# A ternary weight pass in half-size pieces, with six load slots and a float32 store from the POOL queue

## The chip, the cores and the metric

One Trainium2 chip, eight cores, each running the same program on its own batch element (weights are the same for all). The metric is device time in microseconds of the slowest core. The engines are TensorE (PE), VectorE (DVE), ScalarE (ACT), GpSimd (POOL) and SyncE (SP, which here only issues DMA transfers); each runs its own queue in order, and they meet through semaphores.

## What is computed

A two-layer "sandwich" network over x of shape (8, 2048, 1024). The change touches the ternary weights of the feed-forward block of layer 0:

```python
def _ternary(w):
    scale = jnp.maximum(jnp.mean(jnp.abs(w)), 1e-08)
    w_t = jnp.clip(jnp.round(w / scale), -1.0, 1.0)
    return w + jax.lax.stop_gradient(w_t - w)
h = jnp.einsum('bsd,fd->bsf', x, _ternary(W1)) + b1     # W1 (4096, 1024)
h = jax.nn.gelu(h, approximate=False)
out = jnp.einsum('bsf,df->bsd', h, _ternary(W2)) + b2   # W2 (1024, 4096)
# order of the blocks, each with layernorms and a residual:
# layer 0 causal attention -> layer 0 ffn (above) -> layer 1 attention -> layer 1 ffn
```

Every core needs the mean of |W| over each of the two 16 MB matrices, and then each element compared with plus and minus half that mean, which gives -1, 0 or 1.

## The kernel before

The kernel works stage by stage on the 2048 rows of its batch element, with barriers between the stages. First a layernorm of x and the product with W_qkv (to some 460 us), then the convolved values C_tm (to 547 us), then the attention of layer 0 in 16 iterations, one for each block of 128 rows (L721 to L841). After it come the layernorm in front of the feed-forward block, the feed-forward block itself (L930 on, which reads the ternary weights from the scratch tensors w1t_sc and w2t_sc), and layer 1.

An attention iteration i does, in this order on each queue: DVE copies the scores out of PSUM (L728), POOL masks the diagonal block (L735), DVE takes the row maximum (L744), ACT takes Exp (L750); PE computes the scores of i+1 (L710) and then the transposes of P (L771); DVE copies them (L780), makes the diagonal correction (L788, L799), PE multiplies with C_tm (L816, L820), DVE copies the result out (L836) and takes layernorm statistics (`LNB.stats`, in which POOL squares at L208).

The ternary work on W1 and W2 is cut into steps, a list `b0_steps` of closures. Each iteration takes 5 steps from the list (2 in iteration 0) and emits their instructions between the scores of i+1 and the transposes (L759 to L761), so on ACT they stand behind Exp of i and on DVE between the row maximum of i and the first copy L780 of i. There are 65:

- 32 steps of pass 1 (`mk_pass1`): SP loads 128 x 2048 float32 (1 MB) into one of the two slots of `tw` (L555), ACT takes Abs with a sum per row into `asums` (L563). The load of a slot waits until Abs has used it.
- 1 step `tau_step`: the sums are reduced and turned into the thresholds `taus`.
- 32 steps of pass 2 (`mk_pass2`): SP loads the same 1 MB again (L637), DVE makes `thr` (L645, tensor_scalar) and `wtb` (L652, scalar_tensor_tensor, bfloat16), and SP stores `wtb` to w1t_sc or w2t_sc (L661). `thr` and `wtb` are one buffer each. Loads and stores are issued by SP in the order of the steps.

After the loop any steps left are emitted, and the statistics of the 16 blocks are finished.

Of the kernel before, what the change touches and what calls it, by code (L numbers as in the profile page):

```python
# [20 lines left out]
REG1 = 40960  # L21
# [292 lines left out]
def build(debug=(), phases="ABCD"):  # L314
# [7 lines left out]
    out = nc.dram_tensor("out", [T, D], F32, kind="ExternalOutput").ap()  # L322
# [4 lines left out]
    kb = KB(nc, ctx)  # L327
# [6 lines left out]
    sm = kb.sbuf("sm", [128, 16], F32)  # L334
# [179 lines left out]
    if "B" in phases:  # L514
        NW = 4096 * D
        reg1_free = qkv_done
        asums = kb.sbuf("asums", [128, 32], F32)
# [20 lines left out]
        ps_sc = ps_b0  # L538
        batches = []
        for b in range(16):  # L540
            batches.append((W1r[:, 2 * b:2 * b + 2, :], b))
        for b in range(16):
            c, h = b // 2, b % 2
            batches.append((W2r[:, c:c + 1, h * 2048:(h + 1) * 2048], 16 + b))
        b0_state.update(red_tok={0: None, 1: None}, st_tok=None, vthr_tok=None)

        def mk_pass1(src_ap, col):
            def step():
                slot = col % 2
                twa = tw[:, slot * 2048:(slot + 1) * 2048]  # L550

                def _(sync, w=b0_state["red_tok"][slot], ds=dts[slot],
                      w2=(reg1_free if col < 2 else None)):
                    wait(sync, w, w2)
                    ds.inc(sync.dma_start(out=twa.rearrange("p (c d) -> p c d",  # L555
                                                            c=src_ap.shape[1]),
                                          in_=src_ap))
                kb.q(_)
                ltok = dts[slot].tok()

                def _(s, ltok=ltok, pv=b0_state["red_tok"][1 - slot]):
# [4 lines left out]
                b0_state["red_tok"][slot] = cs.tok()  # L566
            return step

        def tau_step():
            red_all = cs.tok()  # L570
            for m, (c0, c1) in enumerate(((0, 16), (16, 32))):
                def _(v, m=m, c0=c0, c1=c1, w=red_all):
                    wait(v, w)
                    cv.inc(v.tensor_reduce(sm[:, 9 + m:10 + m], asums[:, c0:c1],
                                           AX.X, ALU.add))
                kb.v(_)
            tsum_tok = cv.tok()

            def _(t, w=tsum_tok, w2=vof):
                wait(t, w, w2)  # L580
                t.matmul(ps_sc[0:1, 0:1], sm[:, 9:10], ones_c[:], start=True, stop=True)
                ct.inc(t.matmul(ps_sc[0:1, 1:2], sm[:, 10:11], ones_c[:],
                                start=True, stop=True))
            kb.t(_)
            ttot = ct.tok()

            def _(v, w=ttot):
                wait(v, w)
                cv.inc(v.tensor_scalar_mul(tot_sb[0:1, 0:2], ps_sc[0:1, 0:2], 1.0 / NW))
            kb.v(_)  # L590
            vv1 = cv.tok()

# [25 lines left out]
            kb.v(_)  # L618
            b0_state["tau_tok"] = cv.tok()

        W1s = w1t_sc.rearrange("(c p) d -> p c d", p=128)
        W2s = w2t_sc.rearrange("(c p) d -> p c d", p=128)

        def mk_pass2(src_ap, col):
            def step():
                m = 0 if col < 16 else 1
                slot = col % 2
                twa = tw[:, slot * 2048:(slot + 1) * 2048]
                if col < 16:
                    dst = W1s[:, 2 * col:2 * col + 2, :]  # L630
                else:
                    c, h = (col - 16) // 2, (col - 16) % 2
                    dst = W2s[:, c:c + 1, h * 2048:(h + 1) * 2048]

                def _(sync, w=b0_state["red_tok"][slot], ds=dts[slot]):
                    wait(sync, w)
                    ds.inc(sync.dma_start(out=twa.rearrange("p (c d) -> p c d",  # L637
                                                            c=src_ap.shape[1]),
                                          in_=src_ap))
                kb.q(_)  # L640
                ltok = dts[slot].tok()
# [6 lines left out]
                th1 = cv.tok()  # L648
# [6 lines left out]
                vthr = cv.tok()  # L655
                b0_state["vthr_tok"] = vthr
                b0_state["red_tok"][slot] = vthr

                def _(sync, dst=dst, w=vthr):
                    wait(sync, w)  # L660
# [3 lines left out]
                kb.q(_)  # L664
                b0_state["st_tok"] = dst_sem.tok()
            return step

        for src_ap, col in batches[:32]:
            b0_steps.append(mk_pass1(src_ap, col))
        b0_steps.append(tau_step)  # L670
        for src_ap, col in batches:
            b0_steps.append(mk_pass2(src_ap, col))


    def outln_ap(i):
        return bass.AP(q_fm, 128 * i, [[q_fm.shape[1], 128], [T, ND], [1, 128]])

    with ExitStack() as pha:
# [42 lines left out]
        for i in range(NT):  # L721
# [1662 lines left out]
```

How the kernel before makes its waits and increments, by code:

```python
    def inc(self, ins, n=None):  # L67
        n = self.step if n is None else n
        ins.then_inc(self.h, n)
        self.val += n
        return (self.h, self.val)
# [5 lines left out]
def wait(eng, *toks):  # L77
    for tk in toks:
        if tk is None:
            continue
        h, v = tk
        if v > 0:
            eng.wait_ge(h, v)
```

## Time and profile before

| | |
|---|---|
| Two runs | 5993.47 and 6022.48 us, median 6007.98 us |
| Profiled execution | 5992.68 us, its slowest core (core 3) has a span of 5991.1 us |
| Spans of the eight cores | 5939.5 to 5991.1 us |
| Granted TensorE clock, mean of the span | 0.70 of full speed on every core |
| Attention of layer 0 with the ternary steps | about 547 to 1240 us of the span |
| Pass 1 of the ternary steps | first load at 547.0 us, last Abs at 701.3 us |
| Pass 2 of the ternary steps | first threshold at 709.9 us, last store issued at 1150.6 us |

Starts are counted from the first instruction of the span. In a row of the timeline the text in square brackets is the time for which the engine sat idle before the instruction, and what ended that idle time. A row with SPq is the issue of a DMA by SP; its duration is that of the issue, not of the transfer.

### The profile page before, as it was taken

Reading aid. Unit: us, or ns where it says so; the run is one execution under the profiler, and the core shown is the slowest. Engines: PE = TensorE matmul, PEld = TensorE weight load, DVE = VectorE, ACT = ScalarE, POOL = GpSimd, SP = SyncE. Lnnn points to the kernel's source line nnn. Section 1 sums busy time; section 2 is a strip of 40 time slices with the busy share of each in tenths; the row PEclk is TensorE's granted clock in tenths of the full one; section 3 lists DMA queues with packets and bytes.
Section 4 is the critical chain, followed back from the end, with each engine's and each line's share of the span. In section 5 each row is a group of like instructions: output and inputs, shape, how many; then the busy total and the mean of one; then the engine's idle time right before and its main releaser. Section 6 shows DMA issues by size and latency. Waiting matters only on the chain.

```text
span 5991.1 us, 41540 instructions; the slowest of 8 cores (5939.5 to 5991.1 us)
## 1 busy us (share of the span) xinstructions
PE 2868.1 (48%) x11532; PEld 1136.3 (19%) x11532; DVE 1916.7 (32%) x4762; ACT 854.7 (14%) x828; POOL 335.0 (6%) x234
## 2 busy tenths in 40 slices
PE   0672322305656565631542021663342198988970
PEld 0221111102111111100210020221112033333330
DVE  4225444362000000004455642333335222222234
ACT  0002500002031312120000000001100222223220
POOL 2000000020000000002012300000010000000001
PEclk9995665656666666655665555775575599999995
DMA  1212533212444344430000004000000311111103
GB/s 28 28 14 70 199 110 105 77 56 49 87 78 83 78 84 83 81 60 0 1 28 29 0 1 42 0 0 0 14 0 1 57 29 29 29 29 29 29 4 109
DMA packets 494200, 274.39 MB, mean 46 GB/s; under 512 B 439680, under 2 KB 447904, under 8 KB 489888
## 3 DMA queue, kind: packets, MB, share of 16 engines
q1 hardware_dynamic: 438784, 218.18, 14.6%
q0 software_dynamic: 55200, 53.56, 5.9%
q8 instruction: 108, 1.77, 0.1%
q14 instruction: 108, 0.88, 0.1%
HBM read 190.97 MB, written 33.55 MB: 37 GB/s over the span
## 4 chain that ended last, share of the span: by engine, by line
PE 40%; DVE 22%; DMA 14%; issue 9%; ACT 6%; POOL 5%; SPq 2%; DVEq 1%; POOLq 0%; ACTq 0%
DMA w2tb<-w2t_sc 7%; POOL sq_scr L208 4%; PE ps_m5a L2289 4%; PE ps_o L1004 4%; PE ps_m5b L2289 4%; PE ps_i5a L2250 4%; PE ps_i5b L2250 4%; DMA tw<-L_ffn_W 3%; PE ps_qkv L441 3%; DVE lnst L214 3%; PE ps_h L956 3%; SPq L938 2%; DVE n1e L1935 1%; PE ps_q L1950 1%; PE ps_o L816 1%
## 5 line engine op out<-in xcount | busy, mean ns | idle before, releaser
L1004 PE MATMUL ps_o<-w2tb,h_g 128*128 128x512 bf16 x1024 | 437.3, 579 | 289.8 <-DMA w2tb<-w2t_sc 258.3
L956 PE MATMUL ps_h<-act_fm,w1tb 128*128 128x512 bf16 x1024 | 280.7, 423 | 161.7 <-DMA w1tb<-w1t_sc 79.3
L2289 PE MATMUL ps_m5a<-w2b,scaled 128*128 128x512 bf16 x1024 | 261.8, 402 | 111.6 <-DVE scaled L2272 111.6
L2262 ACT ACT_TABLE_LOAD x128 | 164.2, 1283 | 769.5 <-PE ps_i5a L2250 697.1
L2289 PE MATMUL ps_m5b<-w2b,scaled 128*128 128x512 bf16 x1024 | 256.7, 396 | 0.0
L1039 DVE TENSOR_REDUCE smB<-out2g 128x1 f32<-128x1024 bf16 x16 | 19.5, 1220 | 732.5 <-ACT out2g L1027 732.5
L2250 PE MATMUL ps_i5a<-act_fm,w1b 128*128 128x512 bf16 x1024 | 234.1, 382 | 26.9 <-DMA w2b<-L_ffn_w 26.9
L2272 DVE TENSOR_TENSOR scaled<-scaled,rw2b_eg 128x512 bf16<-128x512 bf16 x256 | 97.4, 421 | 450.0 <-ACT scaled L2262 450.0
L2250 PE MATMUL ps_i5b<-act_fm,w1b 128*128 128x512 bf16 x1024 | 231.5, 379 | 0.0
L1004 PEld LDWEIGHTS ps_o<-w2tb,h_g 128*128 128x128 bf16 x1024 | 108.5, 122 | 617.2 <-issue 606.8
L208 POOL TENSOR_TENSOR sq_scr<-X 128x1024 f32<-128x1024 f32 x96 | 181.6, 1892 | 771.4 <-issue 489.4
L441 PE MATMUL ps_qkv<-n_fm,wbuf 128*128 128x512 bf16 x768 | 183.1, 381 | 81.9 <-DVE q_fm L455 22.7
L214 DVE TENSOR_REDUCE lnst<-sq_scr 128x1 f32<-128x1024 f32 x144 | 175.7, 1220 | 123.0 <-POOL sq_scr L208 123.0
L1950 PE MATMUL ps_q<-n1e,qp_b 128*128 128x512 bf16 x256 | 125.2, 489 | 187.4 <-DVE n1e L1935 129.5
L300 PE MATMUL ps_trF<-idbf,tmd 128*128 128x128 bf16 x256 | 32.4, 306 | 328.3 <-DVE tmd L288 328.3
L256 ACT ACT_TABLE_LOAD x10 | 12.8, 1283 | 1214.2 <-DVE lnst L246 1214.2
L956 PEld LDWEIGHTS ps_h<-act_fm,w1tb 128*128 128x128 bf16 x1024 | 97.3, 105 | 310.1 <-issue 236.9
L750 ACT ACT_TABLE_LOAD x16 | 20.5, 1283 | 926.3 <-DVE sm L744 926.3
L2303 DVE TENSOR_TENSOR X<-X,ps_m5a 128x512 f32<-128x512 f32 x128 | 88.0, 687 | 188.4 <-PE ps_m5a L2289 188.4
L2289 PEld LDWEIGHTS ps_m5a<-w2b,scaled 128*128 128x128 bf16 x1024 | 100.9, 101 | 249.2 <-issue 145.5
L771 PE MATMUL ps_at<-idbf,P_sb 128*128 128x128 bf16 x136 | 13.8, 247 | 266.3 <-DVE AT_sb L780 239.6
L710 PE MATMUL ps_s<-k_fm,q_fm 128*128 128x512 bf16 (+3 forms) x320 | 90.3, 456 | 98.9 <-DVE S_sb L728 96.9
(311 smaller groups left out, 4185.7 us busy)
## 6 DMA issues: line engine op xcount, KB each, us to landing
tw<-L_ffn_W SPq DMA_DIRECT2D x64, 1024.0 KB, 5.8
w1b<-L_ffn_w POOLq DMA_DIRECT2D x8, 2048.0 KB, 13.8
w2b<-L_ffn_w POOLq DMA_DIRECT2D x8, 2048.0 KB, 22.9
w1t_sc<-wtb SPq DMA_DIRECT2D x16, 512.0 KB, 3.2
w2t_sc<-wtb SPq DMA_DIRECT2D x16, 512.0 KB, 3.4
xt<-L_attn_x SPq DMA_DIRECT2D x16, 512.0 KB, 3.6
x_sc<-X SPq DMA_DIRECT2D x16, 512.0 KB, 2.6
xt<-x_sc SPq DMA_DIRECT2D x16, 512.0 KB, 4.1
```

What stands on the lines that cost most here:

```text
L208: cg.inc(g.tensor_tensor(sq, src_ap, src_ap, ALU.mult))
L214: cv.inc(v.tensor_reduce(va, sq, ax, ALU.add))
L441: t.matmul(pb[:], wbuf[:, slot * 4096 + kc * 512 + fc4 * 128: slot * 4096 + kc * 512 + (fc4 + 1) * 128], n1_fm[:, kc * T + tg * 512: kc * ...
L710: ins = t.matmul(ps_s[bk][:, 0:w1c - w0c], q_fm[:, kc * T + i * 128: kc * T + (i + 1) * 128], k_fm[:, kc * T + w0c: kc * T + w1c], start=( ...
L938: ds.inc(sync.dma_start(out=w1tb[:, slot * 4096 + dc * 512:slot * 4096 + (dc + 1) * 512], in_=w1t_sc[p * 512:(p + 1) * 512, dc * 128:(dc + ...
L956: t.matmul(pb[:, half * 512:(half + 1) * 512], w1tb[:, slot * 4096 + kc * 512 + fl * 128: slot * 4096 + kc * 512 + (fl + 1) * 128], act_fm ...
L1004: ins = t.matmul(ps_o2[u][:, half * 512:(half + 1) * 512], h_g[:, fc * 512 + sub * 128:fc * 512 + (sub + 1) * 128], wslice[:, half * 512:( ...
L1950: t.matmul(ps_q3[:], qp_b[:, fl:fl + 128], n1e[:, cc * 512:(cc + 1) * 512], start=st_, stop=sp)
L2250: ins = t.matmul(ps_i5[bk][:, half * 512:(half + 1) * 512], w1b[:, slot * 8192 + cc * 1024 + ic * 128: slot * 8192 + cc * 1024 + (ic + 1) ...
L2262: cs.inc(s.activation(scaled[:, ipr * 1024:(ipr + 1) * 1024], ps_i5[bk][:], AF.Gelu))
L2272: ins = v.tensor_mul(scaled[:, ic * 512:(ic + 1) * 512], scaled[:, ic * 512:(ic + 1) * 512], rw2b_eg[:])
L2289: ins = t.matmul(ps_m5[bk][:], scaled[:, ic * 512 + u * 128:ic * 512 + (u + 1) * 128], w2b[:, slot * 8192 + ic * 1024 + half * 512: slot * ...
```

## The change

The pieces become half as large and their number doubles: 64 steps of 128 x 1024 in either pass. `tw` has six slots of 1024 columns in place of two of 2048 (24 KB per partition in place of 16). Each step's load is emitted by a separate function `prefetch`, six steps ahead of the step itself: six at the start, one with each step; when pass 1 is over, a step of its own emits the first six loads of pass 2. `thr` and `wtb` are float32 in place of bfloat16 (4 KB per partition as before). The store is issued from POOL's queue in place of SP's and converts float32 to bfloat16 on its way to the unchanged scratch tensors. In pass 2 the threshold operation no longer waits for the store before; the second operation, which writes `wtb`, does. `wtb` stays one buffer. The two reductions in `tau_step` are put into one block with one semaphore increment. An empty step (`tau_switch_step`) stands between the two halves of pass 2. There are 131 steps in all, and each iteration emits 9 (4 in iteration 0).

```diff
@@ mk_pass1 and the buffers
-        tw = kb.at("tw", [128, 2 * 2048], F32, REG1)
-        thr = kb.at("thr", [128, 2048], BF16, REG1 + 16384)
-        wtb = kb.at("wtb", [128, 2048], BF16, REG1 + 20480)
-        dts = [kb.dsem("t0"), kb.dsem("t1")]
+        NSLOT = 6
+        tw = kb.at("tw", [128, NSLOT * 1024], F32, REG1)
+        thr = kb.at("thr", [128, 1024], F32, REG1 + 24576)
+        wtb = kb.at("wtb", [128, 1024], F32, REG1 + 28672)
+        dts = [kb.dsem("t%d" % k) for k in range(NSLOT)]
...
+        def emit_load(src_ap, col):
+            slot = col % NSLOT
+            twa = tw[:, slot * 1024:(slot + 1) * 1024]
+
+            def _(sync, w=b0_state["slot_free"][slot], ds=dts[slot],
+                  w2=(reg1_free if col < NSLOT else None)):
+                wait(sync, w, w2)
+                ds.inc(sync.dma_start(out=twa.rearrange("p (c d) -> p c d",
+                                                        c=src_ap.shape[1]),
+                                      in_=src_ap))
+            kb.q(_)
+            return twa, dts[slot].tok()
...
@@ mk_pass2
-                def _(v, m=m, ltok=ltok, w=b0_state["st_tok"]):
-                    wait(v, ltok, b0_state["tau_tok"], w)
+                def _(v, m=m, w=ltok, pv=b0_state["g_prev"],
+                      tt=b0_state["tau_tok"]):
+                    wait(v, w, pv, tt)
                     cv.inc(v.tensor_scalar(thr[:], twa, taus[:, 2 * m + 1:2 * m + 2],
                                            1.0, ALU.is_ge, ALU.subtract))
                 kb.v(_)
...
-                def _(v, m=m, th1=th1):
-                    wait(v, th1)
-                    cv.inc(v.scalar_tensor_tensor(wtb[:], twa, taus[:, 2 * m:2 * m + 1],
+                def _(v, m=m, w=g1, st=b0_state["st_tok"]):
+                    wait(v, w, st)
+                    cv.inc(v.scalar_tensor_tensor(wtb[:], twa,
+                                                  taus[:, 2 * m:2 * m + 1],
                                                   thr[:], ALU.is_gt, ALU.add))
...
-                def _(sync, dst=dst, w=vthr):
-                    wait(sync, w)
-                    dst_sem.inc(sync.dma_start(
+                def _(g, dst=dst, w=g4):
+                    wait(g, w)
+                    dst_sem.inc(g.dma_start(
                         out=dst, in_=wtb[:].rearrange("p (c d) -> p c d",
                                                       c=dst.shape[1])))
-                kb.q(_)
+                kb.g(_)
                 b0_state["st_tok"] = dst_sem.tok()
...
+        for k in range(64):
+            def mk(k=k):
+                def step():
+                    _p1[k][1]()
+                    if k + NSLOT < 64:
+                        _p1[k + NSLOT][0]()
...
@@ the attention loop
-            for _k in range(5 if i else 2):
+            for _k in range(9 if i else 4):
                 if b0_steps:
                     b0_steps.pop(0)()
```

## Rows read from the trace of the kernel before

**Rows 1.** Page, part 1: busy time, share of the span, instructions.
```profile
PE 2868.1 (48%) x11532; PEld 1136.3 (19%) x11532; DVE 1916.7 (32%) x4762; ACT 854.7 (14%) x828; POOL 335.0 (6%) x234
```

**Rows 2.** Timeline of ACT: start us, duration us, instruction, idle before.
```profile
566.25 1.28 ACT L750 ACT_TABLE_LOAD   x1 [4.68 <-DVE sm L744]
...
568.16 1.28 ACT L563 ACT_TABLE_LOAD   x1
...
571.53 1.28 ACT L563 ACT_TABLE_LOAD   x1
...
704.01 1.28 ACT L750 ACT_TABLE_LOAD   x1 [0.73 <-DVE sm L744]
705.30 1.15 ACT L750 ACTIVATE P_sb<-S_sb,sm 128x1024 bf16<-128x1024 f32 x1
...
1211.87 2.00 ACT L750 ACTIVATE P_sb<-S_sb,sm 128x2048 bf16<-128x2048 f32 x1
```

**Rows 3.** Waits, 545 to 710 and 710 to 1155 us: total us, times, longest.
```profile
ACT L563 <- DMA tw<-L_ffn_W: 27.8, 19, 3.3
...
DVE thr L645 <- DMA tw<-L_ffn_W: 176.3, 25, 8.9
```

**Rows 4.** Timeline of DVE and SP's queue, one step of pass 2 in iteration 10.
```profile
903.55 1.28 DVE L645 TENSOR_SCALAR thr<-tw,taus 128x2048 bf16<-128x2048 f32 x1
...
904.93 2.35 DVE L652 SCALAR_TENSOR_TENSOR wtb<-tw,taus,thr 128x2048 bf16<-128x2048 f32 x1
...
907.35 0.38 SPq L661 DMA_DIRECT2D w1t_sc<-wtb  x1
...
907.83 0.42 SPq L637 DMA_DIRECT2D tw<-L_ffn_W  x1
914.25 1.28 DVE L645 TENSOR_SCALAR thr<-tw,taus 128x2048 bf16<-128x2048 f32 x1 [6.97 <-DMA tw<-L_ffn_W]
```

**Rows 5.** Windows: stretch, length, busy us per engine, clock, DMA share, GB/s.
```profile
547.00:704.00 157.00, 69.06 (x257) 28.10 (x258) 66.73 (x218) 119.81 (x117) 15.58 (x15) 0.63 0.67 221
```

**Rows 6.** Timeline of DVE around iteration 7, and one row of iteration 14.
```profile
706.64 0.27 DVE L574 TENSOR_REDUCE sm<-asums 128x1 f32<-128x16 f32 x2 [2.77 <-ACT P_sb L750]
...
709.87 1.29 DVE L645 TENSOR_SCALAR thr<-tw,taus 128x2048 bf16<-128x2048 f32 x1
...
742.84 2.35 DVE L652 SCALAR_TENSOR_TENSOR wtb<-tw,taus,thr 128x2048 bf16<-128x2048 f32 x1
...
765.91 1.28 DVE L645 TENSOR_SCALAR thr<-tw,taus 128x2048 bf16<-128x2048 f32 x1
...
1182.53 0.69 DVE L780 COPY AT_sb<-ps_at 128x1024 bf16<-128x1024 bf16 x1 [5.46 <-PE ps_at L771]
```

**Rows 7.** Groups of instructions by line and form: xcount, busy us, mean ns.
```profile
L2170 DVE SCALAR_TENSOR_TENSOR X<-ps_om,rs_all,X 128x1024 f32<-128x1024 f32 x16 | 19.4, 1277 | 9.0 <-PE ps_om L2155 9.0
...
L288 DVE TENSOR_SCALAR X<-X,lnst 128x1024 f32<-128x1024 f32 x16 | 13.0, 812 | 1.7
```

**Rows 8.** DMA issues: xcount, KB each, median us from issue to landing.
```profile
w1b<-L_ffn_w POOLq DMA_DIRECT2D x8, 2048.0 KB, 13.8
...
w1t_sc<-wtb SPq DMA_DIRECT2D x16, 512.0 KB, 3.2
...
x_sc<-X SPq DMA_DIRECT2D x16, 512.0 KB, 2.6
...
basis_b<-L_attn_basis POOLq DMA_DIRECT2D x1, 512.0 KB, 6.2
...
scl<-L_attn_decay_logit POOLq DMA_DIRECT2D x1, 0.0 KB, 1.6
```

**Rows 9.** Timeline of DVE and POOL: a hop between them, an issue by POOL.
```profile
893.42 1.23 DVE L836 CAST q_fm<-ps_o 128x1024 bf16<-128x1024 f32 x1 [7.53 <-PE ps_o L820]
...
894.86 1.89 POOL L208 TENSOR_TENSOR sq_scr<-q_fm 128x1024 f32<-128x1024 bf16 x1 [62.24 <-DVE q_fm L836]
...
4740.40 0.88 POOL L2214 DMA_DIRECT2D w1b<-L_ffn_w  x1
```

More of the change, by code:

```diff
@@ L537, in build, with prefetch, _ @@
         ps_b0 = kb.psum("ps_b0", [128, 4], F32, scope_b0ps)
-        ps_sc = ps_b0
         batches = []
[L540 to L545, printed above, removed]
+        for b in range(32):
+            batches.append((W1r[:, b:b + 1, :], b))
+        for b in range(32):
+            c, h = b // 4, b % 4
+            batches.append((W2r[:, c:c + 1, h * 1024:(h + 1) * 1024], 32 + b))
+        b0_state.update(slot_free={k: None for k in range(NSLOT)},
+                        abs_prev=None, g_prev=None, st_tok=None, tau_tok=None)
+        def emit_load(src_ap, col):
[9 more added lines that the diff above has]
+            return twa, dts[slot].tok()
         def mk_pass1(src_ap, col):
+            load = {}
+            def prefetch():
+                load["twa"], load["tok"] = emit_load(src_ap, col)
             def step():
[L549 to L557, printed above, removed]
-                kb.q(_)
-                ltok = dts[slot].tok()
-                def _(s, ltok=ltok, pv=b0_state["red_tok"][1 - slot]):
+                slot = col % NSLOT
+                def _(s, ltok=load["tok"], twa=load["twa"],
+                      pv=b0_state["abs_prev"]):
                     wait(s, ltok, pv)
@@ L565, in step, with _ @@
                 kb.s(_)
-                b0_state["red_tok"][slot] = cs.tok()
-            return step
+                b0_state["abs_prev"] = cs.tok()
+                b0_state["slot_free"][slot] = cs.tok()
+            return prefetch, step
         def tau_step():
             red_all = cs.tok()
[L571 to L576, printed above, removed]
+            def _(v, w=red_all):
+                wait(v, w)
+                v.tensor_reduce(sm[:, 9:10], asums[:, 0:32], AX.X, ALU.add)
+                cv.inc(v.tensor_reduce(sm[:, 10:11], asums[:, 32:64], AX.X, ALU.add))
+            kb.v(_)
             tsum_tok = cv.tok()
@@ L619, in tau_step, with tau_switch_step @@
             b0_state["tau_tok"] = cv.tok()
+        def tau_switch_step():
+            pass
         W1s = w1t_sc.rearrange("(c p) d -> p c d", p=128)
@@ L624, in mk_pass2, with prefetch @@
         def mk_pass2(src_ap, col):
+            load = {}
+            def prefetch():
+                load["twa"], load["tok"] = emit_load(src_ap, 64 + col)
             def step():
[L626 to L630, printed above, removed]
-                else:
-                    c, h = (col - 16) // 2, (col - 16) % 2
-                    dst = W2s[:, c:c + 1, h * 2048:(h + 1) * 2048]
-                def _(sync, w=b0_state["red_tok"][slot], ds=dts[slot]):
-                    wait(sync, w)
[L637 to L641, printed above, removed]
-                def _(v, m=m, ltok=ltok, w=b0_state["st_tok"]):
-                    wait(v, ltok, b0_state["tau_tok"], w)
+                m = 0 if col < 32 else 1
+                slot = (64 + col) % NSLOT
+                if col < 32:
+                    dst = W1s[:, col:col + 1, :]
+                else:
+                    c, h = (col - 32) // 4, (col - 32) % 4
+                    dst = W2s[:, c:c + 1, h * 1024:(h + 1) * 1024]
+                twa, ltok = load["twa"], load["tok"]
+                def _(v, m=m, w=ltok, pv=b0_state["g_prev"],
+                      tt=b0_state["tau_tok"]):
+                    wait(v, w, pv, tt)
                     cv.inc(v.tensor_scalar(thr[:], twa, taus[:, 2 * m + 1:2 * m + 2],
@@ L654, in step @@
                 kb.v(_)
[L655 to L661 removed]
+                g4 = cv.tok()
+                b0_state["g_prev"] = g4
+                b0_state["slot_free"][slot] = g4
+                def _(g, dst=dst, w=g4):
+                    wait(g, w)
+                    dst_sem.inc(g.dma_start(
@@ new lines, in build @@
+        _p1 = [mk_pass1(s_, c_) for s_, c_ in batches]
+        _p2 = [mk_pass2(s_, c_) for s_, c_ in batches]
+        for k in range(NSLOT):
+            _p1[k][0]()
+        for k in range(64):
[4 more added lines that the diff above has]
+                        _p1[k + NSLOT][0]()
+                    elif k + NSLOT < 64 + NSLOT:
+                        pass
+                return step
+            b0_steps.append(mk())
@@ new lines, in build, with _pf2_initial, mk, step @@
+        b0_steps.append(tau_step)
+        def _pf2_initial():
+            for k in range(NSLOT):
+                _p2[k][0]()
+        b0_steps.append(_pf2_initial)
+        for k in range(32):
+            def mk(k=k):
+                def step():
+                    _p2[k][1]()
+                    if k + NSLOT < 64:
+                        _p2[k + NSLOT][0]()
+                return step
+            b0_steps.append(mk())
+        b0_steps.append(tau_switch_step)
+        for k in range(32, 64):
+            def mk(k=k):
+                def step():
+                    _p2[k][1]()
+                    if k + NSLOT < 64:
+                        _p2[k + NSLOT][0]()
+                return step
+            b0_steps.append(mk())
```

17 lines of the change are left out of this document (6 added, 11 removed).

## Prediction

> **What bounds the kernel now.** I read the page first: VectorE (DVE) is busy for 32% of the span and PE for 48%, so no engine is full and each stage has its own limit [rows 1]. The edit touches only work that is woven into the 16 iterations of the layer-0 attention (some 547 to 1240 us), so I went to that stretch: the waits, the instructions of ScalarE (ACT), then those of DVE. All counts and sums below are for the profiled execution; everything outside the stretch I take as unchanged.
>
> *Pass 1 (|W| sums on ACT), iterations 0 to 6.* An iteration ends when ACT gets to the next Exp (L750). Exp stands behind the five Abs steps in ACT's queue, and it starts at 704.01 us in iteration 7 having waited 0.73 us for its own input [rows 2]: up to there ACT sets the pace. One Abs step back to back takes 571.53 - 568.16 = 3.37 us, of which 1.28 us are a table load that every Abs has in front of it [rows 2]. Waits of ACT for the tile tw are 27.8 us over the pass [rows 3].
>
> *Pass 2 (ternary weights on DVE), iterations 7 to 13.* DVE waits 176.3 us in 25 waits for the load of tw [rows 3]. The order shows why: SP issues the load of the next slot only behind the store of this one, the store waits for DVE, and the first DVE operation of the next step starts 914.25 - 907.83 = 6.4 us after that load's issue, 6.97 us after DVE fell idle [rows 4]. All of the stage stands behind DVE, so these waits are on the path. One step of 2048 columns costs DVE 1.28 + 0.10 + 2.35 = 3.73 us of work, and all but the first of an iteration a wait on top.
>
> **The change, part by part.**
>
> *Abs in halves.* 64 activations of 1024 columns for 32 of 2048. Exp of 1024 columns takes 1.15 us and Exp of 2048 takes 2.00 us [rows 2], so half the columns save 0.85 us and the table load, the accumulator read and the gaps stay: 3.37 - 0.85 = 2.52 us per half. Nine of them are 22.7 us. An iteration adds the Exp block, 568.16 - 566.25 = 1.9 us at iteration 1 and 0.1 us more each time (Exp grows by 128 columns). From Exp 1 at 566.25, six iterations give 6 x 22.7 + (1.9 + 2.0 + 2.1 + 2.2 + 2.3 + 2.4) = 149.1, so Exp 7 is at 715.4 in place of 704.0. By then 4 + 6 x 9 = 58 Abs are done; the last six come behind Exp 7: 715.4 + 2.6 + 6 x 2.52 = 733.1.
>
> *Six slots and loads ahead, in pass 1.* They remove the 27.8 us of waits, which the sum above already leaves out. The loads must bring 512 KB (0.524 MB) in 2.52 us, 208 GB/s; the stretch now moves 221 GB/s with two slots [rows 5]. That is covered with little to spare: were it 200 GB/s, 54 halves would each be 0.1 us longer, 6 us in all.
>
> *Tau.* The reduction needs the last Abs. DVE, which now starts it at 706.64 and the first threshold at 709.87 [rows 6], waits until 733.2 and starts the threshold at 736.4.
>
> *Pass 2 on DVE.* The threshold is now float32 to float32 on 1024 columns: 0.81 us, by L288 of that shape [rows 7]. The second operation of 1024 columns takes 1.28 us by L2170 [rows 7]. The loads are up to six ahead: a slot comes free every 5 to 6 us and the load takes under 6.4 us for twice the size [rows 4], so the load waits go. What is late next is the store. wtb is still one buffer, so the second operation of step k+1 waits for the landing of store k, and store k can't start before the second operation of k ends. Only the threshold lies under that. So each half but the first of an iteration costs 1.28 us + L, where L runs from the end of the operation to its next start.
>
> *The store moves from SP to the POOL queue* and writes bf16 in HBM from float32 in SBUF. L is the hop from DVE to POOL (893.42 + 1.23 to 894.86, 0.21 us [rows 9]), the time from issue to landing Y, and an estimated 0.2 us back. The trace has no such store. From below: SP's float32 store of the same 512 KB takes 2.6 us [rows 8], which is the floor; POOL spends 0.88 us on an issue where SP's store takes 0.38 [rows 4, 9], which makes it 3.1. From POOL's own loads: a few bytes land in 1.6 us, 2048 KB in 13.8 [rows 8], so a quarter of it is (13.8 - 1.6) / 4 + 1.6 = 4.65, an upper value because the first of those loads has its neighbour beside it. From above: basis_b, 512 KB of float32 read and cast in pieces of 1 KB, 6.2 us. Now 512 KB of bf16 stored just ahead of a load take 3.2 us where that other store has 2.6 [rows 8]; the new store is beside a load too, as the same DVE operation frees the slot for SP. I take Y = 4.0, between 3.1 + 0.6 and 4.65, so L = 4.4, with bounds 3.0 (Y = 2.6) and 6.6.
>
> The Trainium skill (DMA: Bandwidth & Descriptors, Anatomy of one DMA) puts a POOL transfer at 2.0 us plus its bytes over 436 GB/s. That would be 3.2 us for 512 KB, an L of 3.6 and a change of about +12 us in the sum below; this trace's POOL loads are slower than that rule, 13.8 us for 2048 KB.
>
> POOL's other work isn't queued behind anything new that matters: the mask of iteration i+1 (L735) stands behind the iteration's last store, but needs DVE results that come some 15 us later. SP loses its stores.
>
> *Steps per iteration.* 131 steps at 4 + 9 per iteration end in iteration 15; 65 at 2 + 5 ended in 13. Pass-2 halves: 1 in iteration 7, 9 in each of 8, 9, 10, then 8 (the empty switch step), 9, 9, 9 in 11 to 14 and 1 in 15.
>
> **Sum.** *Before:* 28 steps from iteration 8 on, 28 x 3.73 = 104.4 us. Of the 176.3 us of waits 20.4 are in iteration 7 (709.87 to the end of its fourth step at 742.84 + 2.35 = 745.19 is 35.3, less 4 x 3.73); 155.9 are left. 260.3 us together. *After:* an iteration of 9 halves is 0.91 + 9 x 1.28 + 8L = 12.4 + 8L; six of them and one of 8 (11.2 + 7L) are 85.6 + 55L. In iteration 14 DVE now waits 5.46 us at 1182.53 for Exp and the transposes [rows 6], which the steps fill: 80.1 + 55L. The single half in 15 lies under the same kind of wait. *Iteration 7:* the half ends at 736.4 + 2.2 = 738.6, the rest of the iteration takes 765.91 - 745.19 = 20.7 as before, so the next begins at 759.3, 6.6 us earlier than 765.91. Net: 80.1 + 55L - 260.3 - 6.6 = 55L - 186.8. With L = 4.4 that is **+55 us**. Break-even is at L = 3.4. The profiled execution took 5992.7 us, so about 6048 on its level; the median of the two runs shown is 15 us higher at 6008.0, and 6008 + 55 = 6063 is my number.
>
> **Rivals.**
>
> *A: POOL can't prepare the store while DVE's threshold runs* (+94 us, 6102). The threshold of k+1 starts some 0.1 us after the operation of k ends and runs 0.81; POOL would issue at 0.21. If the two exclude each other, 0.7 us goes onto each L: 5.1, so 55 x 5.1 - 186.8 = +94. For it: L288 handles 1024 float32 in 0.81 us where L2170 takes 1.28, so the threshold is in a faster form; against: no row here has the two together. The Trainium skill (SBUF — State Buffer, Who interferes with whom) says that such a form of tensor_scalar holds a port pair that POOL needs, for the whole instruction; no run here shows it yet.
>
> *B: the store is slow, and the kernel is slower by over 2%* (like basis_b, Y = 6.2, L = 6.6: +176 us, 6184). The point from which it decides is 55L - 186.8 > 120, L > 5.6. For it: small POOL transfers are already dear and each store meets a load in the engines; against: its pieces are four times those of basis_b.
>
> *C: the store is quick* (L of 3.0 to 3.8, -22 to +22 us). Then the change is even. To be 2% faster L would have to be 1.2 us, less than the 1.6 us in which a few bytes land from POOL, so that needs something that I don't see, such as Abs losing its table load, 64 x 1.28 us, of which pass 1 would give back its share.
>
> **Chances.** About 2% (120 us) is what a measurement of this kernel can tell from no change. Forecast (L 3.8 to 4.8): 0.50; A: 0.22; B: 0.15; C: 0.10; faster by over 2%: 0.03. Forecast, A and C are within 2%: 0.82; slower 0.15; faster 0.03. The range runs from C's middle, L = 3.2 (-11 us, 5997), to just past B's point, L = 5.75 (+130 us, 6138).
>
> **What the new profile would show.** No wait of DVE for tw in iterations 8 to 14; instead DVE idle ahead of its second operation until a DMA from wtb has landed, 55 waits, each about 3.5 us (L less the threshold). Abs at 2.5 us a step without waits, Exp 7 near 715, tau near 733, iteration 8 near 759, the last pass-2 half in iteration 15. The stores' time to landing decides: 4.0 us right, 4.7 A, 5.2 or more B. What would make it wrong beyond these: loads in pass 1 that don't keep up, or stages behind 1240 us that change.

## The result, and the profile after

| | before | after |
|---|---|---|
| Median of the runs | 6030.3 us (10 runs, 5993.5 to 6113.9) | 6142.2 us (12 runs, 6124.2 to 6256.9) |
| Ratio to before | | 1.0209, 95% interval 1.0158 to 1.0261 |
| Profiled execution, span of its slowest core (core 3 in both) | 5991.1 us | 6130.4 us |
| The stretch, from the table load of Exp 0 to that of L256 | 549.78 to 1239.40, 689.6 us | 546.69 to 1359.55, 812.9 us |

The changed kernel is slower by 2.1%, some 126 us. The ratio and the 126 us go by the executions in the faster of the chip's two states, the medians and ranges in the table by all of them, which is why 6142.2 / 6030.3 gives only 1.9%. The interval, 1.6 to 2.6%, is clear of no change; whether the loss is above or below 2% it doesn't settle.

The time is just outside the stated range, 6142 against 6138. The change, +126 us, is just inside the +130 us at which that range ended: the kernel before came out 22 us higher than the 6008 us from which I counted. What is off is the size, +126 us where +55 was forecast.

Of the 139 us between the two profiled spans 123 are in the attention stretch. Behind it, where no instruction was changed, the changed kernel takes 19 us longer, and it reaches the stretch 3 us earlier.

The page of the changed kernel, busy times and DMA issues, against [rows 1, 8]:

```profile
span 6130.4 us, 42482 instructions; the slowest of 8 cores (6096.2 to 6130.4 us)
...
PE 2870.8 (47%) x11532; PEld 1139.4 (19%) x11532; DVE 1930.2 (31%) x4826; ACT 905.3 (15%) x924; POOL 369.9 (6%) x298
...
tw<-L_ffn_W SPq DMA_DIRECT2D x128, 512.0 KB, 4.6
...
w1t_sc<-wtb POOLq DMA_DIRECT2D x32, 256.0 KB, 5.0
w2t_sc<-wtb POOLq DMA_DIRECT2D x32, 256.0 KB, 5.3
```

A store "lands" when the semaphore says that its data have arrived; the last number of a DMA row is the median time from issue to landing. A "half" is one step of 128 x 1024. DVE has 14 us more work and ACT 51 us; neither explains 123. The stores stand out: half the bytes of before in HBM, and 5.0 to 5.3 us to land where they took 3.2. The waits from 730 to 1340 us (total us, times, longest) show who pays, against [rows 3]:

```profile
DVE wtb L664 <- DMA w1t_sc<-wtb: 133.9, 28, 5.8
DVE wtb L664 <- DMA w2t_sc<-wtb: 127.2, 27, 5.9
```

There is no wait of DVE for tw left. In its place stand 55 waits for the store, 261.1 us where there were 176.3. On DVE, which paces pass 2, that makes 85 us more of waiting. The first threshold comes 26 us later after Exp 0 than before (732.64 - 546.69 against 709.87 - 549.78), since pass 1 in halves takes longer, and DVE has 14 us more work: 125 us together, for the 123 of the stretch. So even at the old sum of waits the change would have cost some 40 us. One half of pass 2 in the timeline, against [rows 4]:

```profile
937.86 1.28 DVE L664 SCALAR_TENSOR_TENSOR wtb<-tw,taus,thr 128x1024 f32<-128x1024 f32 x1 [5.70 <-DMA w1t_sc<-wtb]
939.22 0.33 SPq L555 DMA_DIRECT2D tw<-L_ffn_W  x1
939.32 0.75 DVE L657 TENSOR_SCALAR thr<-tw,taus 128x1024 f32<-128x1024 f32 x1 [0.18 <-DVE wtb L664]
939.68 0.53 POOL L674 DMA_DIRECT2D w1t_sc<-wtb  x1 [7.38 <-DVE wtb L664]
...
944.84 1.28 DVE L664 SCALAR_TENSOR_TENSOR wtb<-tw,taus,thr 128x1024 f32<-128x1024 f32 x1 [4.77 <-DMA w1t_sc<-wtb]
```

The operation that writes wtb ends at 939.14. That one event releases two transfers: SP issues the next load into the freed slot at 939.22, and POOL issues the store 0.46 us later, at 939.68. The next operation starts at 944.84, so L is 5.70 us here. Over all 55 waits L is the mean wait, 261.1 / 55 = 4.75, plus 0.18 + 0.75 for the gap and the threshold that run before the wait begins: 5.68 us.

The trace of the changed kernel holds an experiment of its own. Six slots ahead of the end SP has no more loads to issue; its last one is issued at about 1276 us, the end of this row of four issues (1253.78 + 22.26). DVE from there on:

```profile
1253.78 22.26 SPq L555 DMA_DIRECT2D tw<-L_ffn_W  x4
...
1274.36 1.28 DVE L664 SCALAR_TENSOR_TENSOR wtb<-tw,taus,thr 128x1024 f32<-128x1024 f32 x1 [4.81 <-DMA w2t_sc<-wtb]
...
1281.96 1.28 DVE L664 SCALAR_TENSOR_TENSOR wtb<-tw,taus,thr 128x1024 f32<-128x1024 f32 x1 [5.39 <-DMA w2t_sc<-wtb]
...
1286.76 1.28 DVE L664 SCALAR_TENSOR_TENSOR wtb<-tw,taus,thr 128x1024 f32<-128x1024 f32 x1 [2.59 <-DMA w2t_sc<-wtb]
...
1291.56 1.28 DVE L664 SCALAR_TENSOR_TENSOR wtb<-tw,taus,thr 128x1024 f32<-128x1024 f32 x1 [2.59 <-DMA w2t_sc<-wtb]
```

The wait halves from one store to the next. The landing times of wtb's stores in two windows say the same, first 755 to 1282 us, then 1284 to 1335 us:

```profile
DMA to landing us min/median/max: 4.5/5.3/6.2
```
```profile
L674 POOL DMA_DIRECT2D w2t_sc<-wtb x6: 532/532/597, 1283.8 to 1333.5; - x6
DMA to landing us min/median/max: 2.9/2.9/2.9
```

With a load issued just ahead of it a store takes 5.3 us, without one 2.9. The threshold runs in both windows, and POOL's issue takes 0.53 us (median) in both. The very last store has no threshold over it, as DVE has no step left, and it lands in 2.9 us too:

```profile
1331.71 1.28 DVE L664 SCALAR_TENSOR_TENSOR wtb<-tw,taus,thr 128x1024 f32<-128x1024 f32 x1 [0.17 <-DVE thr L657]
1333.54 0.60 POOL L674 DMA_DIRECT2D w2t_sc<-wtb  x1 [5.40 <-DVE wtb L664]
```

### The profile page after: what moved, and what is told of

Its sections match the earlier page's. It is cut to its first block, busy times and chain, and to the rows that moved or that the text cites. A ratio compares the mean times of both kernels' runs of the same rounds, so it can differ in the third digit from the quotient of the medians.

```text
span 6130.4 us, 42482 instructions; the slowest of 8 cores (6096.2 to 6130.4 us)
## 1 busy us (share of the span) xinstructions
PE 2870.8 (47%) x11532; PEld 1139.4 (19%) x11532; DVE 1930.2 (31%) x4826; ACT 905.3 (15%) x924; POOL 369.9 (6%) x298
## 4 chain that ended last, share of the span: by engine, by line
PE 38%; DVE 21%; DMA 15%; issue 11%; ACT 7%; POOL 5%; SPq 2%; DVEq 1%; POOLq 0%; ACTq 0%
DMA w2tb<-w2t_sc 7%; POOL sq_scr L208 4%; PE ps_m5a L2333 4%; PE ps_m5b L2333 4%; PE ps_o L1048 4%; PE ps_i5a L2294 4%; PE ps_i5b L2294 4%; PE ps_qkv L441 3%; DVE lnst L214 3%; PE ps_h L1000 2%; DMA w1t_sc<-wtb 2%; DMA w2t_sc<-wtb 2%; SPq L982 2%; DVE n1e L1979 1%; PE ps_q L1994 1%
## 5 line engine op out<-in xcount | busy, mean ns | idle before, releaser
L664 DVE SCALAR_TENSOR_TENSOR wtb<-tw,taus,thr 128x1024 f32<-128x1024 f32 x64 | 82.2, 1284 | 262.9 <-DMA w1t_sc<-wtb 133.9
```

## The experiments

**Theory T:** the store is slow because the load for the freed slot is issued ahead of it and its data are in the same DMA engines. **Rivals:** the way over POOL, or the conversion, is slow by itself; POOL can't work while DVE's threshold runs (rival A of the prediction); any store beside a load is slow, whatever the order.

All kernels from here on have one thing in common: in the feed-forward block of layer 0 the transposing loads of the ternary weights (into w1tb and w2tb) are plain loads of tiles of the same size, so the numbers of that block are not the reference's. Two of them are only the bases for the others. The stretch in question lies before that block, and I compare its length, from the table load of Exp 0 to that of L256, on the slowest core of each profiled execution if nothing else is said. Within one execution the eight cores' stretches lie 3 to 22 us apart. Runs x1, x3, x4 and x5 are read from their one profiled execution. The runs are told in the order of the argument; x2 was run with x1, ahead of x3 and x4.

**b0_plain and a0_plain: the two kernels with plain loads.**

```diff
-   in_=w1t_sc[p * 512:(p + 1) * 512, dc * 128:(dc + 1) * 128], transpose=True
+   in_=w1t_sc[p * 512 + (dc // 2) * 128:p * 512 + (dc // 2 + 1) * 128,
+              (dc % 2) * 512:(dc % 2 + 1) * 512]
-   in_=w2t_sc[:, fc * 128:(fc + 1) * 128], transpose=True
+   in_=w2t_sc[(fc // 4) * 128:(fc // 4 + 1) * 128, (fc % 4) * 1024:(fc % 4 + 1) * 1024]
```

> The kernel before, but the loads of the ternary weights in the feed-forward block of layer 0 are plain loads of tiles of the same size in place of transposing ones (the weights arrive in the wrong order, so the numbers of that block are not the reference's). It is the base for the experiments on the store, which are all built with the same plain loads. The attention stretch is not touched: Exp of iteration 15 should start within 3 us of 1210.6 us and the table load L256 near 1239. The feed-forward block may be faster or slower by any amount; a guess is that plain loads land in about 3 us like the transposing ones, so the whole within 2% of the kernel before.

> The changed kernel with the same plain loads in the feed-forward block. The change should cost here what it costs there: the last table load of the attention stage near 1359 us and 110 to 135 us more than the base made from the kernel before, store landing 5.2 us, 55 waits of 4.7 us. If the loss came from the feed-forward block, which reads the stored weights, it would shrink here.

Measured: 5885.9 us (ratio to the kernel before 0.9794, 0.9761 to 0.9826) and 6032.5 us (1.0047, 1.0003 to 1.0090), so the plain loads are faster by 2% than the transposing ones, and the change costs 147 us between the medians here. The stretch is 688.9 us in the one (549.98 to 1238.92) and 815.3 us in the other (549.24 to 1364.52), 126 us more. The difference of the medians is above the 110 to 135 us that I expected, that of the stretch is within. As in the first pair, the rest of some 20 us lies outside the stretch. The bulk of the loss is not in the feed-forward block.

**x1_no_loads: the changed kernel without the loads of pass 2.**

```diff
-                load["twa"], load["tok"] = emit_load(src_ap, 64 + col)
+                slot = (64 + col) % NSLOT
+                load["twa"] = tw[:, slot * 1024:(slot + 1) * 1024]
+                load["tok"] = dts[slot].tok()
```

> The changed kernel with plain loads in the feed-forward block and with the 64 loads of pass 2 left out (pass 2 works on what pass 1 left in the slots). Theory T: the store from POOL takes 5.2 us to land because the load into the slot that the same DVE operation frees is issued by SP some 0.5 us ahead of it and is in the same DMA engines; without loads every store lands in 2.9 us as the last six of the changed kernel do, DVE's 55 waits fall from 4.75 to 2.6 us each, and the attention stretch is shorter than with loads by 261 - 143 = 118 us. Rival P (POOL's path or the conversion is slow by itself, or DVE's threshold keeps POOL from its work): the landing stays near 5.2 us and the stretch within 15 us.

Measured: stretch 714.3 us (568.24 to 1282.49), 101 us shorter. The waits and landings of wtb:

```profile
  DMA w2t_sc<-wtb: 88.4, 27
  DMA w1t_sc<-wtb: 72.6, 28
...
DMA to landing us min/median/max: 2.9/2.9/4.1
```

161.0 us of waits in place of 263.5 (135.3 + 128.2 in a0_plain). The whole gain is in these waits. Neither POOL nor the conversion makes a store of 5 us: alone it takes 2.9.

The gain is less than the 118 us expected only on this core and its neighbour. On cores 0 and 1 the stores from some 1100 us on take 3.6 to 4.1 us to land, though no load of their own is there; why was not looked into. On the other six cores the median stays at 2.9 us in that part too, the waits are 141 to 146 us (143 expected), and the stretch is 692.6 to 697.0 us, 118 to 123 us below the 815.3.

**x3_pool_bf16: wtb in bfloat16, the store still from POOL.**

```diff
-        wtb = kb.at("wtb", [128, 1024], F32, REG1 + 28672)
+        wtb = kb.at("wtb", [128, 1024], BF16, REG1 + 28672)
```

> The changed kernel with plain loads in the feed-forward block and wtb in bfloat16: the store still goes from POOL behind the load, but converts nothing and reads half the bytes. The run with the store in bfloat16 from SP ahead of the load landed in 2.4 us and shortened the stretch by 160 us, more than leaving the loads out (101 us); this run tells which part is the order. Theory T (the load ahead of it counts): landing 4.3 to 5.0 us, stretch 10 to 50 us shorter than the 815 us of the changed kernel with plain loads. Rival C (converting, and reading 512 KB for it, is what meets the load): landing 3.3 us or less, stretch 100 us or more shorter.

Measured: stretch 771.6 us (569.31 to 1340.89), 44 us shorter; 220.2 us of waits.

```profile
L674 POOL DMA_DIRECT2D w1t_sc<-wtb x32: 540/540/634, 758.0 to 1022.5; - x32
...
DMA to landing us min/median/max: 2.6/4.3/5.4
```

The 4.3 is the median of all 64. The last six, with no load ahead of them, take 2.6 us, the 58 between 755 and 1261 us, behind a load, 4.5. So float32 with its conversion costs 0.3 us alone (2.9 against 2.6) and 0.8 us behind a load (5.3 against 4.5), and the load costs 1.9 us even when the store has half the bytes to read. The theory holds, with a second, smaller part for the float32.

**x4_load_behind: the load waits until the store has landed.**

```diff
                 b0_state["st_tok"] = dst_sem.tok()
+                b0_state["slot_free"][slot] = dst_sem.tok()
```

> The changed kernel with plain loads in the feed-forward block, where the load into a slot waits until the store of that slot's step has landed (the store itself is as changed: float32, converting, from POOL). The load is then issued as the second operation of the next half starts, some 1.8 us ahead of the next store, so most of its data are through. Theory T: landing between 3.0 and 4.2 us in place of 5.2, stretch 50 to 100 us shorter than 815 us; six slots keep DVE from waiting for tw. Rival B (only the sum of bytes in flight counts, whatever the order): landing 5 us or more, stretch as before within 15 us.

Measured: stretch 717.5 us (549.04 to 1266.50), 98 us shorter than a0_plain; 167.5 us of waits; no wait of DVE for tw.

```profile
842.14 10.13 SPq L555 DMA_DIRECT2D tw<-L_ffn_W  x3
842.17 1.28 DVE L664 SCALAR_TENSOR_TENSOR wtb<-tw,taus,thr 128x1024 f32<-128x1024 f32 x1 [3.25 <-DMA w1t_sc<-wtb]
843.63 0.75 DVE L657 TENSOR_SCALAR thr<-tw,taus 128x1024 f32<-128x1024 f32 x1 [0.18 <-DVE wtb L664]
843.97 0.53 POOL L674 DMA_DIRECT2D w1t_sc<-wtb  x1 [4.93 <-DVE wtb L664]
847.13 1.28 DVE L664 SCALAR_TENSOR_TENSOR wtb<-tw,taus,thr 128x1024 f32<-128x1024 f32 x1 [2.75 <-DMA w1t_sc<-wtb]
...
DMA to landing us min/median/max: 2.9/3.5/4.1
```

The first of the three loads in the SPq row is issued at 842.14, the next store at 843.97. The load still goes ahead of a store, but with a start of 1.8 us in place of 0.46. The same loads and the same stores, in less time, and a landing of 3.5 us in place of 5.3: this is the run that tells the meeting of the two transfers from the sum of the bytes. One line, and of the 126 us 98 are gone, nearly four fifths.

**x2_sp_bf16: the store from SP, ahead of the load.**

```diff
-        wtb = kb.at("wtb", [128, 1024], F32, REG1 + 28672)
+        wtb = kb.at("wtb", [128, 1024], BF16, REG1 + 28672)
...
-                kb.g(_)
+                kb.q(_)
```

> The changed kernel with plain loads in the feed-forward block, with wtb in bfloat16 and the store issued by SP as in the kernel before, so that it stands ahead of the load into the freed slot. Everything else (halves, six slots, float32 thr) stays. Theory T (order against the load is what counts): the store lands in about 2.8 us, L = 0.1 + 2.8 + 0.2 = 3.1 to 3.4 us in place of 5.7, the time 55 x 2.4 = 130 us below the changed kernel with plain loads, so about even with the base made from the kernel before. Rival S (any store beside a load is slow, whichever is first): landing 4.5 to 5 us, less than 50 us gained.

Measured: 5872.3 us (ratio to the kernel before 0.9780, 0.9741 to 0.9820), even with b0_plain (0.9794) and 160 us below a0_plain. Stretch 655.7 us (549.68 to 1205.33), 33 us below b0_plain; 102.5 us of waits.

```profile
  DMA w2t_sc<-wtb: 61.9, 27
  DMA w1t_sc<-wtb: 40.6, 28
...
DMA to landing us min/median/max: 2.0/2.4/4.9
```
```profile
838.81 1.28 DVE L664 SCALAR_TENSOR_TENSOR wtb<-tw,taus,thr 128x1024 bf16<-128x1024 f32 x1 [1.43 <-DMA w1t_sc<-wtb]
840.17 0.33 SPq L674 DMA_DIRECT2D w1t_sc<-wtb  x1
...
840.59 0.39 SPq L555 DMA_DIRECT2D tw<-L_ffn_W  x1
```

The store lands in 2.4 us, a little earlier than the 2.8 expected, although a load is issued 0.42 us behind it. The last stores of the run, with no load behind them, take 2.3 us, so a load behind costs 0.1 us where a load ahead cost 1.9. Against x3 the run changes two things, the order and the queue; alone, a bfloat16 store takes 2.6 us from POOL (x3) and 2.3 from SP, so the queue explains 0.3 of the 2.1 us between 4.5 and 2.4. A store from SP behind its load was not run.

**x5_thr_twice: rival A by itself.** On top of x1_no_loads every threshold operation is done twice.

```diff
                     cv.inc(v.tensor_scalar(thr[:], twa, taus[:, 2 * m + 1:2 * m + 2],
                                            1.0, ALU.is_ge, ALU.subtract))
+                kb.v(_)
+                g0 = cv.tok()
+                def _(v, m=m, w=g0):
+                    wait(v, w)
+                    cv.inc(v.tensor_scalar(thr[:], twa, taus[:, 2 * m + 1:2 * m + 2],
+                                           1.0, ALU.is_ge, ALU.subtract))
```

> The run without the loads of pass 2, in which DVE in addition does the threshold operation of every half twice (same result). It settles the rival of the prediction that POOL can't prepare the store while DVE's threshold runs: the second threshold runs from about 1.1 to 1.9 us after the operation that writes wtb, POOL's issue from 0.55 to 1.1. If the two exclude each other, POOL's issue ends after 1.9 us or the landing grows from 2.9 to 3.7 us or more, and the stretch grows by 55 x 0.8 = 44 us from 714 us. Theory T (they don't, here): issue 0.53 us and landing 2.9 us as without it, stretch longer only by the first threshold of each iteration, 9 x 0.9 = 8 us at most.

Measured: stretch 703.1 us (551.09 to 1254.19), landing 2.9/2.9/3.5 us. One half:

```profile
842.78 0.76 DVE L659 TENSOR_SCALAR thr<-tw,taus 128x1024 f32<-128x1024 f32 x1 [0.18 <-DVE wtb L673]
843.12 0.53 POOL L683 DMA_DIRECT2D w1t_sc<-wtb  x1 [4.28 <-DVE wtb L673]
843.64 0.75 DVE L666 TENSOR_SCALAR thr<-tw,taus 128x1024 f32<-128x1024 f32 x1
846.47 1.28 DVE L673 SCALAR_TENSOR_TENSOR wtb<-tw,taus,thr 128x1024 f32<-128x1024 f32 x1 [2.07 <-DMA w1t_sc<-wtb]
```

POOL issues from 843.12 to 843.65 while the first threshold runs to 843.54 and the second from 843.64 to 844.39, and the next operation starts 3.35 us after the issue; the one after it 3.01, against 3.04 and 2.98 for two halves of x1_no_loads. The stretch is 11 us shorter than x1's 714.3 and not longer, because x1's number is from one of the two cores with late slow stores; against x1's other six cores (692.6 to 697.0) x5's eight (703.1 to 705.9) are 6 to 13 us longer, about the 8 us expected. With the last store of the changed kernel there are landings under no threshold, one and two of them: 2.9 us each time. Rival A is out for this kernel. The Trainium skill (SBUF — State Buffer, Who interferes with whom) states that a DVE tensor_scalar in its two-port form and POOL's preparation of a transfer shut each other out for a whole instruction. No delay of that kind is seen here, if the fast threshold (0.75 us where the second operation takes 1.28) is in that form, which no run shows: 1.5 us of such operations in a row, begun 0.34 us ahead of the issue, leave the landing at 2.9 us.

**x6_two_wtb: two float32 buffers wtb in turn, five load slots.**

```diff
-        wtb = kb.at("wtb", [128, 1024], F32, REG1 + 28672)
-        dst_sem = kb.dsem("ts")
+        wtbs = [kb.at("wtb", [128, 1024], F32, REG1 + 24576),
+                kb.at("wtb2", [128, 1024], F32, REG1 + 28672)]
+        dst_sems = [kb.dsem("ts"), kb.dsem("ts2")]
...
+                wtb, dst_sem = wtbs[col % 2], dst_sems[col % 2]
-                def _(v, m=m, w=g1, st=b0_state["st_tok"]):
+                def _(v, m=m, w=g1, st=b0_state["st2"][col % 2]):
```

> The changed kernel with plain loads in the feed-forward block, with two float32 buffers wtb that take turns and five load slots in place of six to make room. If the single buffer makes the wait, the second operation waits for the store before the last one: the period of a half falls from 1.28 + 5.7 = 7.0 us to 3.5 us at the same landing, stretch 815 - 55 x 3.5 = 620 us, time about 190 us below the changed kernel with plain loads. Rival D (the DMA engines are full, so two stores and more loads in flight slow each other): the landing grows to 7 us or more, or DVE waits for tw again; the period is 4.5 us or more and the stretch 680 us or more.

Measured: ratio to the kernel before 0.9765 (0.9626 to 0.9905), where a0_plain has 1.0047. Core 3 has a stretch of 631.5 us (545.76 to 1177.30), 184 us shorter, and all figures here are its own; on the other seven cores the stretch is 632.4 to 652.9 us.

```profile
  DMA w1t_sc<-wtb: 40.6, 25
  DMA w2t_sc<-wtb: 39.8, 22
...
DMA to landing us min/median/max: 2.9/5.7/7.1
```

The landing is no better, 5.7 us, and the waits are down from 263.5 to 80.4 us. DVE does not wait for tw. So there are two ways out of the same loss, a shorter round trip or one that DVE doesn't wait for. Rival D is out: the same bytes went through in 184 us less, and no core's stretch comes near 680 us.

**x8_sp_two_wtb and x7_full_pieces: what the runs point to.** x8 joins x2 and x6 (bfloat16, SP, two buffers, six slots). x7 also goes back to pieces of 2048 columns, with three slots, the second operation in two halves and three half buffers:

```diff
-        NSLOT = 6
+        NSLOT = 3
+        tw = kb.at("tw", [128, NSLOT * 2048], F32, REG1)
+        thr = kb.at("thr", [128, 2048], BF16, REG1 + 24576)
+        wtbs = [kb.at("wtb0", [128, 1024], BF16, REG1 + 28672),
+                kb.at("wtb1", [128, 1024], BF16, REG1 + 30720),
+                kb.sbuf("wtb2", [128, 1024], BF16)]
...
+                for hh in range(2):
+                    n = (2 * col + hh) % 3
+                    wb, dsm = wtbs[n], dst_sems[n]
...
+                    def _(v, m=m, w=g1, st=b0_state["sts"][n], wb=wb, hh=hh):
+                        wait(v, w, st)
+                        cv.inc(v.scalar_tensor_tensor(
+                            wb[:], twa[:, hh * 1024:(hh + 1) * 1024],
+                            taus[:, 2 * m:2 * m + 1],
+                            thr[:, hh * 1024:(hh + 1) * 1024], ALU.is_gt, ALU.add))
...
-            for _k in range(9 if i else 4):
+            for _k in range(5 if i else 2):
```

> The changed kernel with plain loads in the feed-forward block, mended in two places: wtb in bfloat16 with the store from SP ahead of the load, and two such buffers in turn. Halves, six slots and float32 thr stay. The second operation waits for the store before the last one, which landed 2.4 us after its issue and is long done: the period of a half falls from 7.0 us to DVE's own 2.4 us, and the 815 us of the stretch lose nearly all of their 264 us of waits: 560 us, or 590 if the loads (512 KB in 2.4 us, 219 GB/s, beside the stores) fall behind. The 26 us that the halves cost in pass 1 stay, so it should lie 20 to 40 us behind the version with full pieces. Time about 5775 us.

> A version made from what the runs showed, with plain loads in the feed-forward block: both passes in pieces of 2048 columns as in the kernel before, three load slots in place of two, loads issued ahead, thr and wtb in bfloat16, the operation that writes wtb done in two halves into three half buffers, and each half stored by SP ahead of the next load. DVE needs 1.28 + 2 x 1.28 + 0.46 = 4.3 us a step and waits for nothing if the DMA engines keep up: the 296 us of pass 2 in the kernel before become 138, pass 1 loses up to 20 us of waits. Stretch 540 us against 689 of the base from the kernel before; if the engines can't bring 1 MB and take 0.5 MB in less than 5 us, 560 us. Time 5740 us, between 5720 and 5770. Were the waits merely moved to the load (the engines being full, 7 us a step), the stretch would stay above 620 us.

Measured: x8 5807.7 us, ratio 0.9645 (0.9593 to 0.9698), stretch 590.5 us (550.48 to 1140.94), 35.5 us of waits. x7 5751.8 us, ratio 0.9537 (0.9472 to 0.9603), stretch 545.7 us (552.07 to 1097.72), 28.6 us of waits. Both ratios are to the kernel before; against b0_plain, the kernel before with the same plain loads (0.9794), x7 is 0.9537 / 0.9794 = 0.974, with 143 us less in the stretch. Part of a step of x7:

```profile
846.72 2.48 DVE L672 SCALAR_TENSOR_TENSOR wtb<-tw,taus,thr 128x1024 bf16<-128x1024 f32 x2 [0.17 <-DVE thr L655]
848.07 1.51 SPq L681 DMA_DIRECT2D w1t_sc<-wtb  x2
849.37 1.29 DVE L655 TENSOR_SCALAR thr<-tw,taus 128x2048 bf16<-128x2048 f32 x1 [0.18 <-DVE wtb L672]
849.68 0.42 SPq L558 DMA_DIRECT2D tw<-L_ffn_W  x1
850.83 1.28 DVE L672 SCALAR_TENSOR_TENSOR wtb<-tw,taus,thr 128x1024 bf16<-128x1024 f32 x1 [0.17 <-DVE thr L655]
```

Here DVE goes from step to step in 4.1 us (846.72 to 850.83) with no wait for a transfer. x8 came in 30 us above the first of its two numbers for the stretch, at the second, and 33 us above its time. Its landing was not the 2.4 us that I expected but 4.0 in the median (2.3 to 7.8), and 5.4 (2.0 to 8.8) in x7, though each store is issued ahead of its load. In x2, where DVE waits for every store, it was 2.4. The order alone doesn't keep the round trip short once DVE runs ahead; the further buffers cover most of it. Of the 45 us between x8 and x7 the halves of pass 1 are 19: Exp 7 starts 165.7 us after Exp 0 in x8 (550.48 to 716.16), 146.7 in x7 (552.07 to 698.76).

**The sum, with each run's own L.** The prediction's sum for the stretch is 55L - 186.8 us against the kernel before. With L = waits / 55 + 0.93 of each run, against b0_plain (after: against before):

| | waits us | L us | sum us | measured us |
|---|---|---|---|---|
| after | 261.1 | 5.68 | +126 | +123 |
| a0_plain | 263.5 | 5.72 | +128 | +126 |
| x3_pool_bf16 | 220.2 | 4.93 | +84 | +83 |
| x4_load_behind | 167.5 | 3.98 | +32 | +29 |
| x1_no_loads | 161.0 | 3.86 | +25 | +25 |
| x2_sp_bf16 | 102.5 | 2.79 | -33 | -33 |

Six runs with L from 2.8 to 5.7 us lie within 3 us of one line. L is taken from each run's own waits, so the table tests the rest of the sum, the -186.8 us: all of the stretch but L was right.

## Why the prediction was right or wrong

*Pass 1, right.* ACT's rows in the changed kernel, and DVE's at tau, against [rows 2, 6]:

```profile
563.45 1.28 ACT L794 ACT_TABLE_LOAD   x1 [4.96 <-DVE sm L788]
...
712.19 1.28 ACT L794 ACT_TABLE_LOAD   x1
```
```profile
732.64 0.75 DVE L657 TENSOR_SCALAR thr<-tw,taus 128x1024 f32<-128x1024 f32 x1
...
755.83 0.74 DVE L657 TENSOR_SCALAR thr<-tw,taus 128x1024 f32<-128x1024 f32 x1
```

This execution reached Exp 1 2.80 us earlier than the one before. With that added Exp 7 is at 715.0 (predicted 715.4), the first threshold at 735.4 (736.4) and iteration 8 begins at 758.6 (759.3). The loads kept up.

*Pass 2, form right.* The waits for tw went, 55 waits for the store came, the steps end in iteration 15, the second operation takes 1.284 us (1.28) and the threshold 0.752 (0.81).

*The store, wrong in size.* The step that failed is "I take Y = 4.0 ... so L = 4.4". It is a term of the sum that was mis-sized: Y measured 5.3 us behind a load, and L 5.68. Two of the parts of L were too small, and a third was too large:

- The 0.6 us for the neighbouring load came from a store that SP issues *ahead* of its load [rows 8]. I noted that the new store is beside a load too, and not that it would be behind it: both are released by the same DVE operation, SP takes 0.08 us to issue and POOL 0.54 (939.14 to 939.22 and 939.68). Behind a load the price is 5.3 - 2.9 = 2.4 us. The price from below was sound: alone the store takes 2.9 us, where the floor was 2.6 and the sum of issue and store 3.1. The Trainium skill (DMA: Bandwidth & Descriptors, Issuing engines are not separate DMA queues) says that transfers of all issuing engines run on the same 16 engines and interleave; the runs agree, as SP's load holds up POOL's store. The 3.2 us that the prediction worked out, as an estimate, from the Trainium skill (DMA: Bandwidth & Descriptors, Anatomy of one DMA) for the 512 KB that the store reads are near the 2.9 of the store alone and far from the 5.3 behind a load.
- The hop from DVE to POOL is 0.54 us in front of a DMA issue, and not the 0.21 us in front of POOL's squares [rows 9]; 55 x 0.33 = 18 us. What I added for the way back, 0.2 us, is not seen on top of the landing, which takes back 11 of them.
- The price from POOL's own loads was misread. The page counts a converting transfer by its bfloat16 side: it lists the new store, which reads 512 KB of float32, with 256 KB. So the 2048 KB of w1b, a tile of 128 x 8192 in bfloat16, are 4096 KB of float32, and the store is an eighth of them, not a quarter: (13.8 - 1.6) / 8 + 1.6 = 3.1, not 4.65. That agrees with the 3.1 from issue and floor, and with the 2.9 measured alone. (By the same count basis_b reads 1 MB, twice what I set against its 6.2 us.) The false 4.65 pulled Y up from 3.1 + 0.6 = 3.7 to 4.0. Read rightly, the forecast would have been some +39 us and further off; that the error went the right way is luck.

55 x (5.68 - 4.4) = 70 us, and 55 + 70 = 125 against the measured 123 us of the stretch and 126 us of the ratio. The outcome lies in rival B's region (L over 5.6) by 0.08 us, but for another reason than the one that B leads with: pieces of 4 KB are not slow, as x1 shows. The second thing that B names, a load in the engines, is the cause. A price that decides between within 2% and slower stood on one row of another order; the row of SP's store should have been read as a bound from below, which would have put more than 0.15 on B.

*Left open:* the 16 us that the profiled spans differ by outside the stretch. Behind the stretch each of the eight cores takes 11 to 34 us longer than the same core before, so it isn't one core's accident; the cause was not studied.

## What to carry to other kernels

When a stage waits for a round trip through one buffer, look at what the event that starts the trip also starts. Here one DVE operation freed a load slot and released a store, and the load, which nobody was waiting for for six steps, was issued first and held up the store that everybody waited for: 2.4 us of landing a time, some 118 us in all. Issue the transfer that is awaited first, on the same queue (x2), or hold the other back until it has landed (x4), or give the output a second buffer, so that nobody waits (x6). Six load slots by themselves only moved the wait, from the load (176 us) to the store (261 us); the second output buffer took 184 us off the stretch. And count the bytes of a converting transfer on the same side in every row that is compared. Splitting work in two doubles the fixed part, here a 1.28 us table load per Abs (the halves put the first threshold 26 us later), and the round trips.

## What the runs showed of the hardware

- A store of 128 x 1024 float32 with conversion to bfloat16 from POOL: 2.9 us from issue to landing alone, 3.5 us with the load issued 1.8 us ahead of it, 5.3 us with the load 0.5 us ahead. In bfloat16 from POOL: 2.6 us alone and 4.5 us behind the load; from SP: 2.3 us alone and 2.4 us with a load 0.42 us behind it.
- With several transfers in flight, as DVE no longer waits for each store, SP's store ahead of its load takes 4.0 us (x8) and 5.4 us (x7) in the median.
- POOL's issue of such a store takes 0.53 us, less than the 0.88 us for a load of 2048 KB [rows 9], and starts 0.54 us after the DVE operation that it waits for; SP's issue takes 0.33 us and starts after 0.08 us.
- DVE's float32 tensor_scalar of 0.75 us, once or twice from 0.34 us ahead of POOL's issue, delays neither issue nor landing: 2.9 us with none (last store of the changed kernel), one (x1_no_loads) and two (x5_thr_twice).
- Plain loads of w1tb and w2tb in place of transposing ones make the whole kernel 2.1% faster (b0_plain, 0.9794).
